# A cross-attention and mixture-of-experts kernel: softmax denominators by exp(-ln) on ScalarE with a Newton step, routing steps and scatters at other places

## The chip, the cores and the metric

The kernel runs on one core of a Trainium2 chip. The metric is the device time of one execution in microseconds (us). Five engines work side by side, each through its own queue in order: TensorE (PE in the profile, its weight loads PEld), VectorE (DVE), ScalarE (ACT), GpSimd (POOL) and SyncE (SP, which here only starts DMAs). They wait for each other through semaphores alone.

## The reference, cut to what matters

```python
# x: 4 batches x 1024 rows x 256, ctx: 4 x 154 x 256, 16 heads of 16
q, k, v = heads(layernorm(x) @ Wq.T), heads(ctx @ Wk.T), heads(ctx @ Wv.T)
q, k = layernorm16(q) * 0.5, layernorm16(k)
x = x + softmax(q @ k.T) @ v @ Wp.T + bp
h = layernorm(x)
scores = sigmoid(h @ W_gate_router)                 # 8 experts
sel = top_k(scores + expert_bias, 2)                # weights: their scores, normalised
out = silu(h @ Wg_s) * (h @ Wu_s) @ Wd_s            # shared expert, all rows
out += sum over the 2 of w * (silu(h @ Wg[e]) * (h @ Wu[e]) @ Wd[e])
return x + out
```

## The kernel before, in words

The program is written out by hand, one queue per engine; nothing is reordered by a scheduler. After a start of some 55 us (weights, keys, values, the first three pieces of queries) the attention loop runs over 32 units. A unit is 512 rows and 4 heads; four units (`g`) make a block `n` of 512 rows, and two units, an even and an odd one, make one of 16 **pair steps** (`u // 2`, here 0 to 15). A **piece** is 256 rows (16 of them, `PIECES`).

In each unit PE makes the scores (`scores`), then the weighted values and the denominators of the unit before (`weighted`, into `bankV` and `bankD`), then the scores of the last 26 context rows (`rest_scores`); ACT takes the exponentials, four chunks and the rest chunk (`exps`). In the even unit of a pair step PE goes on with the transpose of finished rows (`turned_out`, which waits for `XR`), the query projection of a later piece (`project`), and the router logits (`routed_out`); in the odd unit with the output projection of a finished piece (`out_project`) and the transpose of queries (`turned_queries`).

DVE, in the odd unit: `queries` (scale to `nq`, cast to the f16 high half, subtract for the low half), `added` (residual and layernorm moments of the piece that `out_project` just made), then, in some pair steps, routing; in the next even unit `stats` (moments of a coming piece), `out_rows` (writes `XR`, the normalised rows), `norm` (reciprocal of `bankD`, two products into `OTT`), `spreads`, `out_logits`. `weighted` of the next odd unit waits for `norm`, since it overwrites the banks.

Routing is done in 4 groups of 1024 rows. Group `c` of 0 to 2 has its steps in the attention loop from pair step 6 + 4c on: `scored` and `chosen(0)` (odd unit), `chosen(1)` (even unit of the next pair step), `counted` (its odd unit), and, after PE's `counts` into `bankR`, `places_of` (even unit of the one after). The next `out_project` overwrites `bankR` and waits for `placed`. The fourth group is routed inside the shared expert.

When a group is placed, POOL scatters its rows to `sorted_rows` in HBM, 16 indirect DMAs of 128 rows for each group; POOL also loads the pieces and adds the bias (`biased`). The shared expert follows the attention loop, 32 tiles in 8 fours; `f_gu` counts the tiles whose first product is made, `f_yd` those that are done. After the last group come 8 scatters of spare rows. Only when all 72 scatters have landed does SP load the sorted rows, and the 72 expert tiles begin; PE is their bound.

## Time and profile before

| | us |
|---|---|
| median of 3 runs | 641.84 (638.38 to 641.88) |
| the profiled execution | 640.1 |
| its span, first to last instruction | 638.3 |
| PE busy | 532.9 (83% of the span) |
| DVE busy | 397.3 (62%) |
| ACT busy | 214.7 (34%) |
| POOL busy | 245.0 (38%) |
| TensorE's granted clock, mean | 0.919 of full |

The busy shares are means over stages that differ: the start to about 55 us, the attention loop to 303, the shared expert to 420, the experts from 428 to about 625. A time in a row counts from the start of the span. A row's second number is the time from the first start to the last end of the instructions that it merges, and what stands in brackets is the idle time of the engine ahead of it and what ended it.

### The profile page before, as it was taken

The numbers are of one execution on the slowest core, as the hardware profiler recorded it, in microseconds if no ns is written. First come the engines' busy times: TensorE is split into PE (matmuls) and PEld (weight loads), VectorE is DVE, ScalarE is ACT, GpSimd is POOL, SyncE is SP. The second block draws the span as 40 slices with busy tenths as digits, with TensorE's granted clock in tenths as the row PEclk, the third lists the DMA queues.
The fourth block names the chain that finished last, engine by engine and source line by source line (L and its number), as shares of the span: only waits on it lengthen the run. The fifth ranks groups of instructions, "written<-read, shape, count | busy, mean of one in ns | idle before, by whom it ended". The sixth has DMA issues, their size and how long they took to land.

```text
span 638.3 us, 11285 instructions
## 1 busy us (share of the span) xinstructions
PE 532.9 (83%) x2964; PEld 329.5 (52%) x2965; DVE 397.3 (62%) x1096; ACT 214.7 (34%) x436; POOL 245.0 (38%) x218
## 2 busy tenths in 40 slices
PE   4756899998899788884857879959999999999990
PEld 3642345554454443433634546636767676767670
DVE  5876688889988886476515664424555555555550
ACT  0246766664567355540102101102222222222210
POOL 5353412111115713321630054623555646564634
PEclk9957999998899688877868999989999999999996
DMA  8904601110112201111521164343565656666544
GB/s 288 343 2 178 152 17 65 37 34 34 34 34 84 90 28 68 51 50 61 179 98 43 41 201 140 121 123 67 85 102 97 101 90 93 115 90 109 86 64 49
DMA packets 41751, 59.71 MB, mean 94 GB/s; under 512 B 6703, under 2 KB 32239, under 8 KB 41232
## 3 DMA queue, kind: packets, MB, share of 16 engines
q0 software_dynamic: 16256, 26.49, 20.4%
q1 hardware_dynamic: 25456, 32.75, 17.8%
q8 instruction: 18, 0.29, 0.2%
q14 instruction: 21, 0.17, 0.1%
HBM read 31.69 MB, written 29.52 MB: 96 GB/s over the span
## 4 chain that ended last, share of the span: by engine, by line
PE 55%; DVE 24%; DMA 7%; issue 7%; POOL 2%; ACT 1%; another core or an unknown queue 1%; POOLq 1%; SPq 1%; DVEq 0%; ACTq 0%
PE bankS L907 16%; PE bankS L923 11%; PE bankV L815 6%; DVE rec L1107 6%; DMA out<-VR,attn 5%; PE bankR L690 5%; PE bankQ L690 2%; PE bankV L819 2%; PE bankQ L914 2%; DVE xstat L1010 1%; PE bankR L914 1%; PE bankS L802 1%; DVE ostat L1117 1%; DVE OTT L1109 1%; DVE X L1115 1%
## 5 line engine op out<-in xcount | busy, mean ns | idle before, releaser
L517 POOL DMA_INDIRECT out<-VR,attn x72 | 111.2, 1544 | 99.0 <-DVE VR L1332 46.1
L462 POOL DMA_INDIRECT sorted_rows<-XR,route x64 | 63.0, 984 | 121.3 <-PE bankS L907 55.0
L907 PE MATMUL bankS<-experts,scores_in 128*128 x288 | 105.2, 498 | 1.6 <-issue 0.6
L664 ACT ACTIVATE scores_in<-bankS 128x192 f32<-128x192 f32 x104 | 34.2, 331 | 188.3 <-PE bankS L907 163.1
L598 ACT ACTIVATE attn<-bankS,bias 128x512 f32<-128x512 f32 x128 | 80.0, 683 | 20.1 <-PE bankS L790 18.3
L1312 DVE TENSOR_TENSOR scores_in<-scores_in,bankS 128x192 f32<-128x192 f32 x104 | 36.4, 354 | 80.9 <-ACT scores_in L664 75.1
L923 PE MATMUL bankS<-experts,scores_in 96*128 x288 | 74.4, 380 | 0.4 <-DVE scores_in L1318 0.4
L815 PE MATMUL bankV<-attn,VS 128*32 128x512 f32 x256 | 66.9, 648 | 6.3 <-DVE OTT L1109 6.3
L907 PEld LDWEIGHTS bankS<-experts,scores_in 128*128 128x128 f32 x288 | 52.5, 192 | 34.0 <-issue 9.7
L817 PE MATMUL bankD<-attn,ON 128*32 128x512 f32 x256 | 66.9, 648 | 0.0
L1107 DVE RECIPROCAL rec<-bankD 128x512 f32<-128x512 f32 x16 | 53.6, 3353 | 5.5 <-PE bankD L821 5.4
L398 POOL DMA_DIRECT2D x_in<-in_xT x13 | 9.6, 737 | 119.5 <-PE bankQ L690 118.5
L923 PEld LDWEIGHTS bankS<-experts,scores_in 96*128 96x128 f32 x288 | 48.9, 190 | 4.9 <-issue 1.0
L1332 DVE TENSOR_TENSOR VR<-bankS,attn 128x256 f32<-128x256 f32 x72 | 30.6, 425 | 30.5 <-PE bankS L923 15.0
L907 PE MATMUL bankS<-wgus_sb,scores_in 128*128 128x384 f32 x128 | 47.4, 504 | 0.0
L923 PE MATMUL bankS<-wds_sb,scores_in 96*128 96x256 f32 x128 | 35.7, 412 | 5.1 <-DVE scores_in L1318 3.7
L815 PEld LDWEIGHTS bankV<-attn,VS 128*32 128x32 f32 x256 | 12.8, 115 | 43.2 <-issue 31.1
L690 PE MATMUL bankQ<-wq_sb,x_in 128*128 128x256 f32 x112 | 33.5, 453 | 0.0
L819 PE MATMUL bankV<-attn,VR 128*32 128x512 f32 x128 | 33.3, 599 | 0.0
L821 PE MATMUL bankD<-attn,OR 128*32 128x512 f32 x128 | 33.3, 599 | 0.0
L914 PE MATMUL bankQ<-id,scores_in 128*96 128x128 f32 x104 | 20.4, 279 | 14.1 <-DVE scores_in L1312 11.8
L907 PEld LDWEIGHTS bankS<-wgus_sb,scores_in 128*128 128x128 f32 x128 | 24.2, 196 | 12.0 <-issue 0.9
(238 smaller groups left out, 868.6 us busy)
## 6 DMA issues: line engine op xcount, KB each, us to landing
VS<-sorted_rows SPq DMA_DIRECT2D x72, 130.0 KB
x_cols<-X2T SPq DMA_DIRECT2D x16, 256.0 KB, 2.0
scores_in<-x_cols SPq DMA_DIRECT2D x16, 256.0 KB
out<-X POOLq DMA_DIRECT2D x8, 512.0 KB
x_in<-in_xT POOLq DMA_DIRECT2D x15, 256.0 KB, 3.9
experts<-in_wgu SPq DMA_DIRECT2D x2, 1536.0 KB, 9.1
X<-in_x SPq DMA_DIRECT2D x1, 2048.0 KB, 16.0
experts<-in_wd SPq DMA_DIRECT2D x2, 768.0 KB, 16.0
```

Of the source, the lines that this page charges most:

```text
L462: pool.indirect_dma_start(sorted_rows.rearrange("s p r -> (s p) r"), bass.IndirectOffsetOnAxis(ap=index, axis=0), rows, None, bounds_check ...
L517: pool.indirect_dma_start(out, bass.IndirectOffsetOnAxis(ap=dest[:, i:i + 1], axis=0), y_out[:, i % 4], None, bounds_check=B * N + SPARE - ...
L598: act.activation(Pb[:, u % 2, c, :], bankS[:, c % GH, :], ACT.Exp, bias=bias[:, b, GH * g + c:GH * g + c + 1] if c < GH else biasR[:, b, g ...
L690: last = pe.matmul(bank[:, t * width:(t + 1) * width], columns(t, k), weights[:, k, :], start=(k == 0), stop=(k == KC - 1))
L815: pe.matmul(bankV[v_at:v_at + 32, :], VS[:, b, GH * g + 2 * c + a_, :], Pb[:, u % 2, 2 * c + a_, :], start=(a_ == 0), stop=False)
L817: pe.matmul(bankD[d_at:d_at + 32, :], ON[:, a_, :], Pb[:, u % 2, 2 * c + a_, :], start=(a_ == 0), stop=False)
L819: pe.matmul(bankV[v_at:v_at + 32, :], VR[:, b, g, 32 * c:32 * c + 32], Pb[:, u % 2, GH, :], start=False, stop=True)
L907: last = pe.matmul(gate_bank(k)[:, 0:2 * F], x_col[:, k, c * P:(c + 1) * P], rhs, start=(c == 0), stop=(c == KC - 1))
L914: last = pe.transpose((bankQ, bankR)[k % 2][0:FP, c * P:(c + 1) * P], h_in[:, k % 2, c * FP:(c + 1) * FP], id32[:, :])
L923: last = pe.matmul(down_bank(k), h_col[0:FP, k, c * P:(c + 1) * P], rhs, start=(c == 0), stop=(c == FC - 1))
L1107: link(dve.reciprocal(rec[:, :], bankD[:, :]))
L1312: dve.tensor_tensor(h_in[:, k % 2], act_g[:, k], gate_bank(k)[:, F:2 * F], ALU.mult).then_inc(f_h[kind], 1)
```

## The change: what it does

**Denominators.** The reciprocal on DVE is replaced. ACT takes `Ln` of `bankD` and then `Exp` of its negative into `rec[:, 0]` (`denominators`), in its queue ahead of the rest chunk's exponential of the even unit. DVE makes one Newton step from that: a product with `bankD`, then a `scalar_tensor_tensor`. The two products into `OTT` stay, with a sign. `OTT` becomes three halves in turn in place of two blocks of two.

**Queries.** The cast to the f16 high half moves from DVE to ACT (`high`), in the loop behind the second chunk's exponential of the odd unit; DVE waits for it ahead of the subtraction.

**Routing.** `chosen(1)` moves from the even unit to the odd unit of the same pair step, ahead of `counted`. `places_of` is cut in two: `sums_of`, two instructions, which read `bankR`, stay in the even unit; the other nine move behind `added` of the odd unit. `out_project` now waits for the two (`r_based`).

**Scatters.** Those of group 0 wait for units (`pv_ready`), those of group 2 for tiles of the shared expert (`f_gu` of at least j), and those of group 3 for `f_gu` of at least 16 + j in place of 12 + j; the stores of finished rows (`set_out`) stand behind other scatters.

```diff
                     for j in range(4 * (m - PIECES + 5), 4 * (m - PIECES + 6)):
+                        pool.wait_ge(pv_ready, UNITS // 2 + 2 + j // 2)
                         scattered(0, j)
...
             for j in range(2 * PT):
+                pool.wait_ge(f_gu["s"], j)
                 scattered(2, j)
...
             for j in range(2 * PT):
-                pool.wait_ge(f_gu["s"], min(TILES, 12 + j))
+                pool.wait_ge(f_gu["s"], min(TILES, 16 + j))
                 scattered(3, j)
-                if j in (0, 1, 3, 7, 11, 15):
-                    set_out((0, 1, 3, 7, 11, 15).index(j))
+                if j in (0, 1, 2, 4, 8, 12):
+                    set_out((0, 1, 2, 4, 8, 12).index(j))
...
+            def high(n):
+
+                act.wait_ge(nq_ready, n + 1)
+                if n >= 1:
+                    act.wait_ge(qt_ready, n)
+                act.activation(qs[:, :, :, :, 0, :].rearrange("p t g j d -> p (t g j) d"),
+                               nq[:, :, :, :, :].rearrange("p t g j d -> p (t g j) d"), ACT.Copy).then_inc(q_hi, 1)
...
+            high(0)
             turned(1)
             turned(3)
             columns_out(0)
+            high(1)
...
+            def denominators(u):
+
+                act.wait_ge(pv_ready, u + 2)
+                if u >= 2:
+                    act.wait_ge(pv_norm, u)
+                act.activation(rec[:, 0], bankD[:, :], ACT.Ln).then_inc(d_log, 1)
+                act.wait_ge(d_log, u // 2 + 1)
+                act.activation(rec[:, 0], rec[:, 0], ACT.Exp, scale=-1.0).then_inc(d_rec, 1)
...
-                        exps(u, (2, 3, 4))
+                        exps(u, (2, 3))
+                        if u >= 2:
+                            denominators(u - 2)
+                        exps(u, (4,))
...
                         exps(u, (0,))
                         if pc < PIECES:
                             root(pc)
+                            exps(u, (1,))
+                            high(pc)
+                        else:
+                            exps(u, (1,))
...
-                        exps(u, (1, 2, 3, 4))
+                        exps(u, (2, 3, 4))
...
-                return times_two(bank, D, lambda t, k: OTT[:, n % 2, k, 256 * (m % 2) + t * P:256 * (m % 2) + (t + 1) * P], wp_sb)
+                return times_two(bank, D, lambda t, k: OTT[:, (2 * n + k) % 3, 256 * (m % 2) + t * P:256 * (m % 2) + (t + 1) * P], wp_sb)
...
-                                pe.wait_ge(placed, c + 1)
+                                pe.wait_ge(r_based, c + 1)
...
-            pe.wait_ge(placed, 3)
+            pe.wait_ge(r_based, 3)
...
-                link(dve.tensor_tensor(nq_h, q_bank(n).rearrange("p (h d) -> p h d", d=HD),
-                                       qr[:, n % 2].unsqueeze(2).to_broadcast([P, TT * H, HD]), ALU.mult))
-                if n >= 1:
-                    dve.wait_ge(qt_ready, n)
+                dve.tensor_tensor(nq_h, q_bank(n).rearrange("p (h d) -> p h d", d=HD),
+                                  qr[:, n % 2].unsqueeze(2).to_broadcast([P, TT * H, HD]), ALU.mult).then_inc(nq_ready, 1)
                 hi, lo = (qs[:, :, :, :, l, :].rearrange("p t g j d -> p (t g j) d") for l in range(2))
-                dve.tensor_copy(hi, nq_h).then_inc(q_hi, 1)
                 dve.wait_ge(q_hi, n + 1)
                 dve.tensor_tensor(lo, nq_h, hi, ALU.subtract).then_inc(qs_ready, 1)
...
-                if g == 0 and n >= 2:
-                    dve.wait_ge(y_ready, 2 * n - 2)
+                if u // 2 >= 3:
+                    dve.wait_ge(y_ready, 2 * ((u // 2 - 3) // 2) + 2)
                 dve.wait_ge(pv_ready, u + 2)
-                link(dve.reciprocal(rec[:, :], bankD[:, :]))
+                dve.wait_ge(d_rec, u // 2 + 1)
+                link(dve.tensor_tensor(rec[:, 1], bankD[:, :], rec[:, 0], ALU.mult))
+                link(dve.scalar_tensor_tensor(out=rec[:, 1], in0=rec[:, 1], scalar=-2.0, in1=rec[:, 0], op0=ALU.add, op1=ALU.mult))
                 for at in (0, GW):
-                    dve.tensor_tensor(OTT[at:at + GW, n % 2, g // 2, :], bankV[at:at + GW, :], rec[GW - at:2 * GW - at, :], ALU.mult).then_inc(pv_norm, 1)
+                    dve.scalar_tensor_tensor(out=OTT[at:at + GW, (u // 2) % 3, :], in0=bankV[at:at + GW, :], scalar=-1.0,
+                                             in1=rec[GW - at:2 * GW - at, 1], op0=ALU.mult, op1=ALU.mult).then_inc(pv_norm, 1)
...
-            def places_of(c, bank):
+            def sums_of(c, bank):
 
                 dve.wait_ge(r_sum, c + 1)
                 link(dve.tensor_tensor(base, carry, bank[:, TT * E:TT * E + E], ALU.add))
-                link(dve.tensor_tensor(carry, carry, bank[:, TT * E + E:TT * E + 2 * E], ALU.add))
+                dve.tensor_tensor(carry, carry, bank[:, TT * E + E:TT * E + 2 * E], ALU.add).then_inc(r_based, 1)
+
+            def places_of(c):
+
+                dve.wait_ge(r_based, c + 1)
                 link(dve.tensor_tensor(slot, slot, of_e(base), ALU.add))
...
-                        c, step = divmod(u // 2 - 7, PP)
+                        c, step = divmod(u // 2 - 8, PP)
                         if c >= 0 and step == 0:
-                            chosen(1)
-                        if c >= 0 and step == 1:
-                            places_of(c, bankR)
+                            sums_of(c, bankR)
...
                         if c >= 0 and step == 1:
+                            chosen(1)
                             counted(c)
+                        if c >= 0 and step == 2:
+                            places_of(c)
...
-            places_of(2, bankR)
+            sums_of(2, bankR)
+            places_of(2)
```

DVE in pair step 8, odd unit, to the even unit of pair step 9, before (`X<-X,bankR` is `added`, `xstat` to `qeps` `stats`, `XR` `out_rows`, `rec` the reciprocal):

```order
L1115 TENSOR_TENSOR X<-X,bankR 128x512
L1117 BN_STATS ostat<-X 128x6 x2
L1120 BN_AGGR omv<-ostat 128x2 x2
L1122 TENSOR_SCALAR omv<-omv 128x2
L1010 BN_STATS xstat<-X 128x6 x2
L1013 BN_AGGR xmv<-xstat 128x2 x2
L1015 TENSOR_SCALAR qeps<-xmv 128x2
L1129 TENSOR_SCALAR XR<-X,omv,orr 128x256 x2
L1107 RECIPROCAL rec<-bankD 128x512
```

The same place in the changed kernel; the rows of `added` and the first three of `places_of` stand ahead of these:

```order
L1224 TENSOR_TENSOR route<-route 128x64
L1225 TENSOR_REDUCE route<-route 128x8
L1226 CAST route<-route 128x2x8
L1227 COPY XR<-route 128x8
L1228 COPY XR<-route 128x2x8
L1229 TENSOR_SCALAR XR<-route 128x8
L1044 BN_STATS xstat<-X 128x6 x2
L1047 BN_AGGR xmv<-xstat 128x2 x2
L1049 TENSOR_SCALAR qeps<-xmv 128x2
L1163 TENSOR_SCALAR XR<-X,omv,orr 128x256 x2
L1139 TENSOR_TENSOR rec<-bankD,rec 128x512
```

All nine remaining instructions of `places_of` now stand between `added` and `XR`; they stood ahead of `nq` in the even unit.

ACT in the even unit of pair step 3, before (`attn<-bankS` are the exponentials, `oln` and `orr` the layernorm's root, `X2T` the transposed rows' way to SBUF, `nq` the squares):

```order
L598 ACTIVATE attn<-bankS,bias 128x512 x2
L603 ACTIVATE oln<-omv 128x2
L605 ACTIVATE orr<-oln 128x2
L598 ACTIVATE attn<-bankS,bias 128x512 x2
L598 ACTIVATE attn<-bankS,biasR 128x512
L611 ACTIVATE X2T<-bankR 128x512
L528 ACTIVATE nq<-bankQ 128x512
```

The same in the changed kernel:

```order
L615 ACTIVATE attn<-bankS,bias 128x512 x2
L629 ACTIVATE oln<-omv 128x2
L631 ACTIVATE orr<-oln 128x2
L615 ACTIVATE attn<-bankS,bias 128x512 x2
L623 ACTIVATE rec<-bankD 128x512
L625 ACTIVATE rec<-rec 128x512
L615 ACTIVATE attn<-bankS,biasR 128x512
L637 ACTIVATE X2T<-bankR 128x512
L534 ACTIVATE nq<-bankQ 128x512
```

The two instructions on `rec` now stand ahead of the rest chunk's exponential, and so ahead of `X2T`.

POOL at the end of group 3, before, with what each waits for (`s_gu` is `f_gu`, `s_yd` is `f_yd`):

```order
L462 DMA sorted_rows<-XR,route 33792x260 [waits s_gu] x4
L456 DMA out<-X 128x4x256 [waits s_yd]
L462 DMA sorted_rows<-attn 33792x260 [waits t_in,spares]
L462 DMA sorted_rows<-attn 33792x260 x7
L456 DMA out<-X 128x4x256 [waits s_yd] x2
```

The same in the changed kernel:

```order
L460 DMA out<-X 128x4x256 [waits s_yd]
L466 DMA sorted_rows<-XR,route 33792x260 [waits s_gu] x3
L466 DMA sorted_rows<-attn 33792x260 [waits t_in,spares]
L466 DMA sorted_rows<-attn 33792x260 x7
L460 DMA out<-X 128x4x256 [waits s_yd] x2
```

The last three scatters of the group, which now wait for the tiles 29 to 31 of `f_gu`, stand straight ahead of the eight spare ones.

## Rows read from the trace of the kernel before

**Rows 1.** Waits of PE, 60 to 310 us: waiter, released by, us, times, longest.

```profile
PE bankR L697 <- DVE XR L1129: 20.9, 6, 7.5
PE bankV L815 <- DVE OTT L1109: 6.3, 10, 1.5
```

**Rows 2.** Timeline of all engines, one full pair step: start, us, engine, line, tiles, count.

```profile
119.74 0.60 PE L697 MATMUL bankR<-id,XR 128*128 128x128 f32 x4
...
126.79 1.89 PE L690 MATMUL bankR<-wp_sb,OTT 128*128 128x256 f32 x8
...
131.58 1.25 ACT L598 ACTIVATE attn<-bankS,bias 128x512 f32<-128x512 f32 x2
...
132.51 3.35 DVE L1107 RECIPROCAL rec<-bankD 128x512 f32<-128x512 f32 x1
...
135.89 1.41 DVE L1109 TENSOR_TENSOR OTT<-bankV,rec 64x512 f32<-64x512 f32 x2
...
136.63 0.62 PE L815 MATMUL bankV<-attn,VS 128*32 128x512 f32 x2 [0.21 <-DVE OTT L1109]
```

**Rows 3.** Timeline of PE at the pair steps with routing.

```profile
165.69 1.11 PE L697 MATMUL bankR<-id,XR 128*128 128x128 f32 x4 [2.15 <-DVE XR L1129]
...
174.96 1.97 PE L690 MATMUL bankR<-wp_sb,OTT 128*128 128x256 f32 x8 [0.19 <-issue]
...
211.17 1.12 PE L697 MATMUL bankR<-id,XR 128*128 128x128 f32 x4 [4.00 <-DVE XR L1129]
...
222.34 1.89 PE L690 MATMUL bankR<-wp_sb,OTT 128*128 128x256 f32 x8
...
230.85 1.12 PE L697 MATMUL bankR<-id,XR 128*128 128x128 f32 x4 [2.38 <-DVE XR L1129]
```

**Rows 4.** Timeline of DVE, routing steps of group 0 that the change moves.

```profile
155.40 0.21 DVE L1151 TENSOR_REDUCE route<-route 128x8 f32<-128x64 f32 x1
...
156.93 0.22 DVE L1157 TENSOR_REDUCE route<-route 128x8 f32<-128x64 f32 x1
...
172.76 0.23 DVE L1184 TENSOR_TENSOR route<-route 128x64 f32<-128x64 f32 x1
...
174.68 0.17 DVE L1191 TENSOR_SCALAR XR<-route 128x8 f32<-128x8 f32 x1
```

**Rows 5.** Timeline before the attention loop, DVE and POOL.

```profile
36.99 2.16 DVE L1039 CAST qs<-nq 128x512 f16<-128x512 f32 x1
...
50.39 4.83 POOL L439 COPY scores_in<-scores_in 32x1024 f16<-32x1024 f16 x4
50.72 1.40 DVE L1041 TENSOR_TENSOR qs<-nq,qs 128x512 f16<-128x512 f32 x1
```

**Rows 6.** First four tiles of the shared expert: scatters (groups by line), then timelines.

```profile
L462 POOL DMA_INDIRECT sorted_rows<-XR,route x16 | 15.6, 975 | 21.9 <-DVE XR L1191 17.4 <-issue 4.6
...
316.87 1.46 PE L907 MATMUL bankS<-wgus_sb,scores_in 128*128 128x384 f32 x4
...
329.72 2.08 PE L923 MATMUL bankS<-wds_sb,scores_in 96*128 96x256 f32 x4 [2.88 <-DVE scores_in L1318]
...
322.08 0.33 ACT L664 ACTIVATE scores_in<-bankS 128x192 f32<-128x192 f32 x1 [5.76 <-remote]
...
312.28 10.11 SPq L354 DMA_DIRECT2D scores_in<-x_cols  x2
```

**Rows 7.** Timelines of PE and POOL at the end of the shared expert.

```profile
402.63 1.46 PE L907 MATMUL bankS<-wgus_sb,scores_in 128*128 128x384 f32 x4
...
412.27 1.46 PE L907 MATMUL bankS<-wgus_sb,scores_in 128*128 128x384 f32 x4
...
427.62 1.11 PE L893 MATMUL bankD<-id,VS 128*128 128x128 f32 x4 [3.50 <-DMA VS<-sorted_rows]
...
404.89 0.97 POOL L462 DMA_INDIRECT sorted_rows<-XR,route  x1 [0.54 <-issue]
...
415.93 0.98 POOL L462 DMA_INDIRECT sorted_rows<-attn  x1 [0.30 <-issue]
```

More of the change, by code:

```diff
@@ L134, in build @@
         x_in = sb("x_in", [P, 2, KC, TT * P])
-        OTT = sb("OTT", [P, 2, KC, QH])
-        rec = sb("rec", [P, QH])
+        OTT = sb("OTT", [P, 3, QH])
+        rec = sb("rec", [P, 2, QH])
         xstat = sb("xstat", [P, EARLY * TT, 6])
@@ L165, in build @@
         c_x, = views(XR[:, :, :].rearrange("p t r -> p (t r)"), (KC, (KT + B) * P))
-        early_x = [x_in[:, 0], x_in[:, 1], OTT[:, 0].rearrange("p k t -> p (k t)")[:, 0:KC * TT * P].rearrange("p (k t) -> p k t", k=KC)]
+        early_x = [x_in[:, 0], x_in[:, 1], OTT[:, 0, 0:KC * TT * P].rearrange("p (k t) -> p k t", k=KC)]
         wgu_sb, wd_sb = views(experts[:, :], (KC, E, 2 * F), (FC, E, D))
@@ L235, in build @@
         q_hi = sem("q_hi")
+        nq_ready = sem("nq_ready")
         act_q = sem("act_q")
@@ L241, in build @@
         pv_norm = sem("pv_norm")
+        d_log = sem("d_log")
+        d_rec = sem("d_rec")
         bias_done = sem("bias_done")
@@ L254, in build @@
         placed = sem("placed")
+        r_based = sem("r_based")
         spares = sem("spares")
@@ L586, in _ @@
             turned(7)
+            high(2)
             columns_out(2)
@@ L642, in _ @@
             out_root(LATE - 1)
+            denominators(UNITS - 2)
             out_columns(LATE - 1)
@@ L1360, in _ @@
             shared(2)
-            places_of(PARTS - 1, late_bank[0])
+            sums_of(PARTS - 1, late_bank[0])
+            places_of(PARTS - 1)
             spare_rows()
```

## The prediction

> **What bounds the kernel now.** I read the waits of PE first, since PE is busy 83% of the span, and of the attention loop alone, since most edits lie there [rows 1]. Two waits matter. Ahead of the transpose of finished rows PE waits for `XR`: 20.9 us in six waits, the longest 7.5. Ahead of `weighted` it waits for `OTT`, which is the wait for `norm`: 6.3 us in ten, the longest 1.5. So all that faster denominators can take from PE's own waits is 6.3 us, and what makes `XR` later is paid in full.
>
> The timeline of a full pair step without routing says why [rows 2]. PE goes from the transposed rows at 119.74 to `out_project` at 126.79, 7.05 us, and its wait for `OTT` is 0.21 us per step of some 13. There is nothing to win in such a step. The reciprocal takes 3.35 us there and begins when the second pair of exponentials on ACT ends (131.58 + 1.25 = 132.8, against 132.51).
>
> The steps with routing are others [rows 3]. `added` follows `out_project` at once, routing follows `added`, then come the moments, then `XR`: all in DVE's order, so each routing instruction in an odd unit delays `XR` by its own time. PE waits there 2.15 us (165.69, behind `counted`), 4.00 (211.17, behind `scored` and `chosen(0)` and among scatters) and 2.38 (230.85). Such a wait costs twice. From 211.17 to the next `out_project` at 222.34 PE needs 11.17 us where the quiet step needs 7.05: 4.1 more: the four transposes take 1.12 in place of 0.60, the lower of the clock's two levels (1.2 in place of 2.4 GHz), and it stays so for a while. From 165.69 to 174.96 it is 9.27, of which 0.3 are the two matmuls of `counts` and 0.19 a wait: 1.7 more.
>
> In the shared expert I read the first four tiles [rows 6]. 16 scatters go out back to back there (975 ns each). PE makes the fourth tile's first product at 316.87, in 1.46 us, and yet ACT starts on it at 322.08 after 5.76 us of idling, released by a source that the profile can't name; and SP's two loads, the first waiting for tile count 2 and the second for 4, spread over 10.11 us from 312.28, to 322.4. Two engines saw PE's count some 3.8 us late. The last product of the four then begins at 329.72, behind another wait of 2.88, and takes 2.08 at the lower clock. So what is left of this four at 312.28 takes 19.5 us; a whole four takes 9.64 later (402.63 to 412.27) [rows 7].
>
> At the end [rows 7] the last scatter of group 3 starts at 404.89, waiting for tile count 27, whose product begins at 402.63; the last spare one starts at 415.93; PE gets its first two expert tiles at 427.62, after waiting 3.50 us for sorted rows.
>
> **The change part by part.** The sum is made against the profiled execution, 640.1 us; the median of the three is 641.84, 1.7 above, and the forecast is moved by that.
>
> *Start.* The high half of the first piece took 2.16 us on DVE beside POOL's work [rows 5], on the path to the first transposes. On ACT it is no trace row; two exponentials of the same 512 columns take 1.25 [rows 2], so some 0.6 each. The subtraction then comes earlier and may meet POOL itself: it took 1.40 once [rows 5] where two `OTT` products of 512 columns take 1.41, 0.7 each [rows 2]. Gain 0.4 to 1.4, taken 1.0.
>
> *Denominators.* New chain: `Ln` 0.7 and `Exp` 0.6 on ACT, product 0.7 and Newton step 0.7 on DVE, with four handovers of 0.03: 2.8 against 3.35 [rows 2]. That is 0.5 shorter where ACT can begin when DVE did; in the quiet step it begins 0.3 later. Behind them in ACT's queue stand the rest chunk and `X2T`, 1.3 us later than now, and PE's router logits wait for `X2T`: I reckon 0.3 us per step, about the wait for `OTT` that goes. `high` on ACT comes 0.3 us after the cast's time in the first pair steps, where the query transposes are waited for. DVE is freed by some 2 us in each pair step, but in the routing steps `XR` stands ahead of `norm`, so none of it reaches PE there. Bounds: 5 of the 6.3 won, or 0.3 lost in each of 13 steps, 4; taken 1 us won.
>
> *Routing.* `chosen(1)` is seven instructions, 155.40 to 157.15, 1.8 us [rows 4]; it stood ahead of `queries`, not of `XR`, and now stands ahead of `XR` in pair steps 7 and 11: 3.6. In step 15 DVE is late by the same 1.8, but there `norm` stands ahead of `XR` and is 2 us shorter: nothing. The nine of `places_of` take 172.76 to 174.85, 2.1 [rows 4], and now delay `XR` behind step 8; behind step 12 no moments of a coming piece stand ahead of `XR` any more, and I take it as covered by that. In return `out_project` no longer waits for `placed`, 0.19 [rows 3], and `queries` come earlier, 0.4 in each of two steps as an estimate from that row. 3.6 + 2.1 - 0.8 = 4.9, bounds 3 and 6.8 (if step 12 isn't covered).
>
> *Clock.* The waits of steps 7 and 11 go from 2.15 and 2.38 to about 4, the length that cost 4.1 more against 1.7 [rows 3]: 2.4 each. Step 8 gets a new one of 2: 1.7. Together 6.5; nothing if the half rate does not last longer. Taken 5.5, since two of the three have a like row.
>
> *Scatters of group 2.* Spread over 16 tiles, four or five in place of 16 stand in the first four. If the late counts come from the burst, the 3.8 us, the 2.88 and the half rate of the last products go: 19.5 less 9.64 is 9.9, and with the half rate of what follows up to 11. Low bound 0, if they come from elsewhere. Taken 9.
>
> *Scatters of group 0* are held back from the eleventh on; the first ten have their counts when POOL gets there. Nothing taken.
>
> *Scatters of group 3.* The last one waits for count 31 in place of 27. Its product begins at 412.27 against 402.63: 9.64 later; one store of rows (0.8) no longer stands behind it. The eight spare scatters follow it 1.28 us apart as now (404.89 to 415.93 less the store, in eight), and everything behind the last landing moves along, with PE idle: 8.8 later [rows 7]. Bounds 8 and 11 (two stores of rows then fall among the loads of sorted rows). No work covers it: PE has nothing but the shared expert ahead of the experts, and already waits there.
>
> Sum: -1.0 - 1.0 + 4.9 + 5.5 - 9.0 + 8.8 = +8.2; 641.84 + 8.2 = 650.
>
> **The rivals.** *The burst was not the cause.* Nothing shows what the unnamed source is, and nine scatters in a row from 404.89 to 416.9 [rows 7] leave the pace of the fours as it is. Then the first four stay as they are: 8.2 + 9 = +17, 659.
>
> *Not slower: bursts cost more than I credit.* The longest wait inside the loop, 4.00 at 211.17, stands among twelve scatters close together. If pacing shortens it to the 2.15 of its like (1.9, and 2.4 of clock), if the first four win all 11, and the lengthened waits cost no clock beyond 2: -1 - 1 + 4.9 + 2 - 11 - 4.3 + 8.8 = -1.6, 640. It decides from a relief of 15 us on. Against it: the first ten scatters of group 0 go out as before.
>
> *Newton's step behind POOL.* It reads two operands from SBUF, as does the subtraction that took 1.40 beside POOL's copies [rows 5]. If one POOL instruction holds it in each of 13 steps for 0.7, of which 0.4 is spare, 4 us; with `XR` steps untouched, +12, 654. Against it: POOL would have to be at work in the same 0.7 us of every step. The Trainium skill (SBUF - State Buffer, "SBUF: two separate sides") states that a DVE operation with two SBUF inputs and a GpSimd operation that reads SBUF lock each other out whole; the row of 1.40 agrees with that, and by this rule the price is this rival's 12 in place of 8.2.
>
> *The change doesn't do what it says* where ACT reaches `Ln` so late that `OTT` comes no earlier; that is within the bounds above.
>
> **How the numbers follow.** Chances: forecast 0.47, burst not the cause 0.15, not slower 0.32, Newton 0.06. A difference of under 1%, 6.4 us, is about what a measurement of this kernel can't tell from none. The forecast lies 1.8 above that line: 0.31 of its chance slower, 0.16 the same. Slower: 0.31 + 0.14 + 0.05 = 0.50; the not-slower case splits 0.20 the same and 0.12 faster; same: 0.16 + 0.20 + 0.02 = 0.38. The range reaches from 2 us below the not-slower case, 638, to the case without relief, 659.
>
> **What would show it.** In the changed kernel's profile: PE's wait for `XR` ahead of the transposes grows from 20.9 to about 26, with waits near 4 in the even units of steps 8 and 12 and a new one near 2 in step 9; the wait for `OTT` shrinks to under 4; the wait for `X2T` grows past 4. The first four of the shared expert take 11 to 13 us. The last spare scatter starts some 12 us after the product of tile 31 begins, and PE's wait for sorted rows ahead of the experts grows by 8 to 10 us. The forecast is wrong if `XR` waits don't grow, if the first four still take 20, or if the experts start no later behind the shared expert's end than now.

## The result, and the profile after

The changed kernel takes 649.73 us (median of 10 runs, 645.88 to 651.51) against 638.69 (10 runs, 636.74 to 641.88): a ratio of 1.0162, 95% interval 1.0135 to 1.0190, or 10.3 us slower. The forecast was 8.2 slower, 650. In the profiled execution the span grew from 638.3 to 647.9 us and the mean granted clock fell from 0.919 to 0.901.

The waits of PE over the attention loop answer to [rows 1]: waiter, released by, us, times, longest.

```profile
PE bankR L731 <- DVE XR L1163: 27.3, 8, 7.3
PE bankR L724 <- ACT X2T L637: 3.2, 3, 1.7
PE bankV L849 <- DVE OTT L1142: 1.7, 2, 0.8
```

The wait for `OTT` went from 6.3 to 1.7, as wanted, and the wait for `XR` from 20.9 in six to 27.3 in eight. PE's timeline shows where (answers to [rows 3]):

```profile
166.72 1.12 PE L731 MATMUL bankR<-id,XR 128*128 128x128 f32 x4 [4.19 <-DVE XR L1163]
...
179.82 1.89 PE L724 MATMUL bankR<-wp_sb,OTT 128*128 128x256 f32 x8
...
187.68 0.66 PE L731 MATMUL bankR<-id,XR 128*128 128x128 f32 x4 [1.72 <-DVE XR L1163]
...
217.75 1.12 PE L731 MATMUL bankR<-id,XR 128*128 128x128 f32 x4 [4.14 <-DVE XR L1163]
...
228.81 1.89 PE L724 MATMUL bankR<-wp_sb,OTT 128*128 128x256 f32 x8
...
239.37 1.12 PE L731 MATMUL bankR<-id,XR 128*128 128x128 f32 x4 [4.43 <-DVE XR L1163]
...
255.51 0.66 PE L731 MATMUL bankR<-id,XR 128*128 128x128 f32 x4 [0.62 <-DVE XR L1163]
...
308.02 1.12 PE L731 MATMUL bankR<-id,XR 128*128 128x128 f32 x4 [7.32 <-DVE XR L1163]
```

Four of the six waits are about as long as before (2.87 and 2.03 in both; 4.14 here, 4.00 there; the last of the loop 7.32 in place of 7.53). The waits behind the moved second choice went from 2.15 to 4.19 and from 2.38 to 4.43, and the moved places made two new ones, 1.72 and 0.62. From the first `out_project` (86.97; 87.78 before) to the last transposes of the loop (308.02; 298.57 before) the loop takes 221.05 us in place of 210.79: 10.3 longer.

The denominators in a quiet step (answers to [rows 2]):

```profile
118.87 0.59 ACT L623 ACTIVATE rec<-bankD 128x512 f32<-128x512 f32 x1
118.91 0.60 PE L731 MATMUL bankR<-id,XR 128*128 128x128 f32 x4
...
120.26 0.69 DVE L1139 TENSOR_TENSOR rec<-bankD,rec 128x512 f32<-128x512 f32 x1 [1.51 <-ACT rec L625]
...
121.71 1.41 DVE L1142 SCALAR_TENSOR_TENSOR OTT<-bankV,rec 64x512 f32<-64x512 f32 x2
```

From PE's transposes at 118.91 to the end of the two products (121.71 + 1.41 = 123.12) it is 4.21; before, from the transposes at 132.75 to 137.30, 4.55. The chain is 0.34 shorter, and a full step still takes 13.0 us.

The first four tiles of the shared expert (answers to [rows 6]):

```profile
317.43 2.74 PE L941 MATMUL bankS<-wgus_sb,scores_in 128*128 128x384 f32 x8
...
322.75 2.77 PE L941 MATMUL bankS<-wgus_sb,scores_in 128*128 128x384 f32 x4
...
331.04 0.60 PE L731 MATMUL bankV<-id,XR 128*128 128x128 f32 x4
...
328.07 0.33 ACT L698 ACTIVATE scores_in<-bankS 128x192 f32<-128x192 f32 x1 [2.19 <-PE bankS L941]
```

They take 13.6 us, from 317.43 to 331.04, in place of 22.1 (309.51 to 331.58). ACT's idling of 5.76 ahead of the fourth tile is 2.19, and its releaser has a name.

The end of the shared expert (answers to [rows 7]):

```profile
413.41 1.46 PE L941 MATMUL bankS<-wgus_sb,scores_in 128*128 128x384 f32 x4
...
434.14 1.09 PE L927 MATMUL bankV<-id,VS 128*128 128x128 f32 x4 [13.72 <-DMA VS<-sorted_rows]
437.62 1.11 PE L927 MATMUL bankD<-id,VS 128*128 128x128 f32 x4 [2.39 <-DMA VS<-sorted_rows]
...
415.79 0.97 POOL L466 DMA_INDIRECT sorted_rows<-XR,route  x1 [0.53 <-issue]
...
426.00 0.97 POOL L466 DMA_INDIRECT sorted_rows<-attn  x1 [0.30 <-issue]
```

The last scatter of group 3 starts at 415.79 (404.89 before), the last spare one at 426.00 (415.93), 12.6 behind the start of the product that it hangs on. PE's two waits for sorted rows come to 16.1 us in place of 6.1.

So the loop lost 10.3, the first four won 8.5, the end lost about 10.

### The profile page after: what moved, and what is told of

Read it like the earlier page. It is cut to its first block, busy times and chain, and to the rows that moved or that the text cites. A ratio compares the mean times of both kernels' runs of the same rounds, so it can differ in the third digit from the quotient of the medians.

```text
span 647.9 us, 11356 instructions
## 1 busy us (share of the span) xinstructions
PE 539.0 (83%) x2964; PEld 332.8 (51%) x2965; DVE 356.9 (55%) x1096; ACT 240.4 (37%) x484; POOL 244.2 (38%) x218
## 3 DMA queue, kind: packets, MB, share of 16 engines
q0 software_dynamic: 16256, 26.49, 20.1%
## 4 chain that ended last, share of the span: by engine, by line
PE 63%; DVE 16%; DMA 7%; issue 6%; ACT 4%; POOL 2%; POOLq 1%; SPq 1%; DVEq 0%; ACTq 0%
PE bankS L941 17%; PE bankS L957 12%; PE bankV L849 7%; PE bankR L724 6%; PE bankQ L724 5%; DMA out<-VR,attn 5%; PE bankV L853 3%; PE bankS L824 2%; PE bankS L836 2%; PE bankQ L948 2%; ACT attn L615 2%; PE bankR L948 2%; PE bankR L731 1%; PE bankD L927 1%; DMA experts<-in_wq 1%
## 5 line engine op out<-in xcount | busy, mean ns | idle before, releaser
L849 PE MATMUL bankV<-attn,VS 128*32 128x512 f32 x256 | 68.9, 664 | 1.7 <-DVE OTT L1142 1.7
L851 PE MATMUL bankD<-attn,ON 128*32 128x512 f32 x256 | 68.9, 664 | 0.0
L941 PE MATMUL bankS<-wgus_sb,scores_in 128*128 128x384 f32 x128 | 49.6, 523 | 0.0
L724 PE MATMUL bankQ<-wq_sb,x_in 128*128 128x256 f32 x112 | 34.9, 468 | 0.0
L957 PE MATMUL bankS<-wds_sb,scores_in 96*128 96x256 f32 x128 | 34.2, 401 | 0.0
L731 PE MATMUL bankR<-id,XR 128*128 128x128 f32 x56 | 10.9, 329 | 27.3 <-DVE XR L1163 27.3
L948 PE MATMUL bankQ<-id,scores_in 128*96 128x128 f32 x104 | 20.9, 284 | 14.7 <-DVE scores_in L1352 14.4
## 6 DMA issues: line engine op xcount, KB each, us to landing
experts<-in_wd SPq DMA_DIRECT2D x2, 768.0 KB, 15.8
```

The costliest lines, as they stand in the source:

```text
L724: last = pe.matmul(bank[:, t * width:(t + 1) * width], columns(t, k), weights[:, k, :], start=(k == 0), stop=(k == KC - 1))
L849: pe.matmul(bankV[v_at:v_at + 32, :], VS[:, b, GH * g + 2 * c + a_, :], Pb[:, u % 2, 2 * c + a_, :], start=(a_ == 0), stop=False)
L851: pe.matmul(bankD[d_at:d_at + 32, :], ON[:, a_, :], Pb[:, u % 2, 2 * c + a_, :], start=(a_ == 0), stop=False)
L941: last = pe.matmul(gate_bank(k)[:, 0:2 * F], x_col[:, k, c * P:(c + 1) * P], rhs, start=(c == 0), stop=(c == KC - 1))
L948: last = pe.transpose((bankQ, bankR)[k % 2][0:FP, c * P:(c + 1) * P], h_in[:, k % 2, c * FP:(c + 1) * FP], id32[:, :])
L957: last = pe.matmul(down_bank(k), h_col[0:FP, k, c * P:(c + 1) * P], rhs, start=(c == 0), stop=(c == FC - 1))
```

## The experiments

Twelve kernels, in three rounds of four (1 to 4, 5 to 8, 9 to 12), each with a median of 4 to 10 runs; the ratio is against runs of the kernel before on the same chip (638.67, 639.38 and 637.52 in the three rounds), and "loop" is the time from the first `out_project` to the last transposes in the one profiled execution.

| kernel | median us | ratio (95%) | loop us |
|---|---|---|---|
| before | 638.69 | 1 | 210.8 |
| changed | 649.73 | 1.0162 (1.0135 to 1.0190) | 221.1 |
| 1 last group early | 641.15 | 1.0047 (1.0009 to 1.0085) | 221.3 |
| 2 routing back | 633.32 | 0.9914 (0.9877 to 0.9952) | 203.4 |
| 3 both back | 626.17 | 0.9828 (0.9747 to 0.9910) | 202.2 |
| 4 burst back | 656.76 | 1.0299 (1.0209 to 1.0389) | 221.4 |
| 5 burst alone undone | 629.55 | 0.9844 (0.9771 to 0.9917) | 211.0 |
| 6 choice moved | 637.95 | 0.9952 (0.9906 to 0.9999) | 218.9 |
| 7 places moved | 626.78 | 0.9807 (0.9733 to 0.9880) | 206.2 |
| 8 routing in gaps | 621.02 | 0.9717 (0.9645 to 0.9789) | 195.8 |
| 9 gaps, earlier end | 618.40 | 0.9718 (0.9668 to 0.9768) | 198.5 |
| 10 high halves back | 624.56 | 0.9806 (0.9766 to 0.9846) | 204.2 |
| 11 as 3, again | 622.74 | 0.9793 (0.9750 to 0.9836) | 200.4 |
| 12 two per tile | 628.73 | 0.9879 (0.9839 to 0.9920) | 207.8 |

How much a loop differs from one execution to the next is seen where the code up to its end is the same: 210.8, 211.0 and 207.8 (before, 5, 12), 221.1, 221.3 and 221.4 (changed, 1, 4), 203.4, 202.2 and 200.4 (2, 3, 11), 195.8 and 198.5 (8, 9). Differences of loops under some 3 us are therefore not read as an effect of the code.

**1. The last group's pacing undone.** In the changed kernel:

```diff
-                pool.wait_ge(f_gu["s"], min(TILES, 16 + j))
+                pool.wait_ge(f_gu["s"], min(TILES, 12 + j))
...
-                if j in (0, 1, 2, 4, 8, 12):
+                if j in (0, 1, 3, 7, 11, 15):
```

> The changed kernel with the pacing of the scatters of group 3 as it was (tile counts 12 to 27, stores of rows behind scatters 0, 1, 3, 7, 11, 15). Theory: the last scatter's tile count sets when the experts start, so PE's wait for sorted rows of 13.72 + 2.39 us falls back to about 3.5 and the time falls from 649.7 by 8.8 to 10, to about 640. Rival (the experts wait for something else that is as late, tile tables or the stores of rows): the time falls by less than 3, to 647 or more.

641.15: 1.15% or 7.3 us below the changed kernel by the ratios, 8.6 by the medians. PE's waits for sorted rows are back at 4.8 us (waits of PE, 340 to 450 us):

```profile
PE bankV L927 <- DMA VS<-sorted_rows: 3.2, 1, 3.2
PE bankD L927 <- DMA VS<-sorted_rows: 1.6, 1, 1.6
```

The rival would have left them. The term stands; by the ratios it is a little below the 8.8 to 10 expected.

**2. The routing undone.** The second choice and the places return to the even units:

```diff
-                        c, step = divmod(u // 2 - 8, PP)
+                        c, step = divmod(u // 2 - 7, PP)
                         if c >= 0 and step == 0:
+                            chosen(1)
+                        if c >= 0 and step == 1:
                             sums_of(c, bankR)
+                            places_of(c)
...
                         if c >= 0 and step == 1:
-                            chosen(1)
                             counted(c)
-                        if c >= 0 and step == 2:
-                            places_of(c)
```

> The changed kernel with the second choice back in the even unit behind norm and the places back in the even unit behind the sums; denominators, queries and scatters stay changed. Theory: the routing ahead of the output rows is what lengthens the waits for XR (27.3 us in eight waits) and with them the half rate behind them: the waits fall to about 21, the loop ends 8 to 10 us earlier, the time is 640 to 642. Rival (the loop is longer by Newton's step and the high halves, through POOL's port or ACT's queue): the loop stays within 3 us of 308, the time is 647 or more.

633.32: 2.48% or 15.8 us below the changed kernel. The direction is the theory's, the size is not: it is one and a half times to twice the 8 to 10 expected. The loop is 17.7 shorter, and 7.4 shorter than before. Of the 17.7, the waits for `XR` are 8.1 (27.3 against 19.2), and 8.4 lie in two stretches behind such waits, from the transposes to the next `out_project` (step 8: 13.10 against 7.26; step 11: 11.06 against 8.48). Moving the routing cost more than the two kernels' difference shows, since the rest of the change won something in the loop that the moved routing ate.

**3 and 11. Both undone.**

> Both of the first two undone at once: what is left of the change are denominators, high halves, and the pacing of groups 0 and 2. Theory (the two losses lie one behind the other on PE's path and add): 630 to 632, faster than both kernels by 1 to 3%. Rival (they share a cover: whichever is later hides the other): 637 to 640, no better than either alone.

> The version with both losses undone, once more beside the others of this chip: its four times spread over 7 us, and the price of the places and of the denominators hangs on it. 624 to 627; with 621 the places cost 4 to 6 as their profile says, with 627 nothing.

626.17 and 622.74, ratios 0.9828 and 0.9793: faster than both kernels, and somewhat beyond what the theory said. Against the first experiment the routing again costs 14 to 16 us (1.0047 less 0.9828 or 0.9793), against the second the pacing of the last group 5.5 to 7.7 (0.9914 less the same two). The two losses add, within the intervals: undone one by one they give 23, together 21 to 24.

**4. The burst back.** The changed kernel without `pool.wait_ge(f_gu["s"], j)` ahead of `scattered(2, j)`.

> The changed kernel without the pacing of the scatters of group 2: sixteen of them go out back to back again in the first four tiles of the shared expert. Theory: the burst holds up PE's counts at the other engines, the first four tiles take about 22 us in place of 13.6 again, and the time rises by 7 to 9, to about 658. Rival (the first four are short for another reason, such as their later start): they stay below 15 us and the time stays within 2 us of 650.

656.76, 1.37% or 8.7 us above the changed kernel. The four tiles take 18.7 us (319.18 to 337.91), less than the 22 expected. PE and POOL in them:

```profile
319.18 2.74 PE L940 MATMUL bankS<-wgus_sb,scores_in 128*128 128x384 f32 x8
...
336.04 2.08 PE L956 MATMUL bankS<-wds_sb,scores_in 96*128 96x256 f32 x4 [3.99 <-issue]
...
317.69 0.97 POOL L466 DMA_INDIRECT sorted_rows<-XR,route  x1 [17.14 <-DVE XR L1228]
...
334.46 0.97 POOL L466 DMA_INDIRECT sorted_rows<-XR,route  x1 [0.30 <-issue]
```

The scatters begin 1.5 us ahead of the first tile here, 3.0 ahead of it before, so less of the four falls under their end. It is the last product that waits, 3.99 us up to 336.04: the scatter at 334.46 is the fourteenth in a row.

**5. The burst alone undone.** The kernel before, with that one wait added.

> The kernel before with one edit: the scatters of group 2 wait for the tile counts of the shared expert. Theory (the burst costs 7 to 8.5 us whatever stands ahead of it, and the loop stays as it was): 630 to 632; the version with both losses undone, at 626.2, then owes 4 to 6 us to denominators and high halves, which would be more than the 2 I gave them. Rival (denominators and high halves are worth nothing in the old order too): 626 to 628, level with that version. The loop's last output rows then come as late as before, near 298.6 against 291 with the new denominators.

629.55: 1.56% or 10.0 us faster from one line, with the loop as before (211.0). The four tiles take 11.8 us, and ACT gets the fourth tile's product in time (PE, then ACT):

```profile
310.02 2.74 PE L908 MATMUL bankS<-wgus_sb,scores_in 128*128 128x384 f32 x8
...
321.84 0.60 PE L698 MATMUL bankV<-id,XR 128*128 128x128 f32 x4
...
318.87 0.33 ACT L665 ACTIVATE scores_in<-bankS 128x192 f32<-128x192 f32 x1 [2.04 <-PE bankS L908]
```

The theory holds. The difference to experiments 3 and 11, 0.2 to 0.5% or 1 to 3 us, is within the intervals; the loops, 202.2 and 200.4 against 211.0, are 8.8 and 10.6 shorter. The loops say more than the times here because of which execution was profiled: that of experiment 5 took 632.59, its longest of four, that of experiment 3 took 622.80, its shortest.

**6 and 7. One half of the moved routing each**, on the version of experiment 3:

```diff
-                        c, step = divmod(u // 2 - 7, PP)
+                        c, step = divmod(u // 2 - 8, PP)
                         if c >= 0 and step == 0:
-                            chosen(1)
-                        if c >= 0 and step == 1:
                             sums_of(c, bankR)
                             places_of(c)
...
                         if c >= 0 and step == 1:
+                            chosen(1)
                             counted(c)
```

is the sixth, and the seventh

```diff
                             sums_of(c, bankR)
-                            places_of(c)
...
+                        if c >= 0 and step == 2:
+                            places_of(c)
```

> The version with both losses undone, with the second choice alone moved ahead of the output rows again. Theory (seven instructions of 1.8 us stand ahead of XR in steps 7 and 11, and the longer waits leave half rate behind them): two waits of 1.7 and 2.9 us go to about 4.2 and 4.4, with 2 to 4 us of half rate behind each: 626 plus 7 to 11. Rival (PE's position against the clock alone decides, and the moved choice costs its 3.6 at most): 626 plus 2 to 4.

> The version with both losses undone, with the places alone moved behind the output projection of the next step. Theory: nine instructions of 2.1 us stand ahead of XR in steps 9 and 13, new waits of 1.7 and 0.6 and little half rate: 626 plus 2 to 5. Rival (PE no longer waits for the places and the waits are covered): within 1 us of 626. If choice and places together come to less than 16, the rest is their sum's own (half rate behind one wait running into the next).

The choice costs 1.2 to 1.6% (against 0.9828 and 0.9793), 8 to 10 us. The loop of experiment 6 is 15 to 18 longer (218.9 against 200.4 to 203.4), but its executions spread over 9 us, from 631.56 to 640.33, and the profiled one, 639.94, lies near the upper end. The places cost nothing by the times (0.9807 lies between the two), although their profile has the new waits (1.72, 0.62, 1.07) and a loop 3 to 6 longer; the times can't tell 4 from nothing there. Choice and places together come to 8 to 10 by the times, less than the 14 to 16 of both at once; whether they strengthen each other stays open, as the times scatter by as much. So the choice is the expensive half, and its price is not in the wait alone. The windows below are PE's, each from the transposes behind a wait for `XR` to the next `out_project`: stretch, us, PE busy, mean granted clock, DMA share, GB/s; first the changed kernel, then experiment 11, then one window of experiment 12, whose loop is the kernel before's (behind a wait of 3.97).

```profile
166.72:179.82 13.10, 13.10 (x58) 0.53 0.12 42
217.75:228.81 11.06, 11.06 (x54) 0.60 0.13 48
239.37:248.76 9.39, 9.39 (x58) 0.77 0.07 28
```

```profile
164.97:172.22 7.25, 7.25 (x58) 1.00 0.22 76
209.28:217.76 8.48, 8.48 (x54) 0.80 0.17 62
```

```profile
211.61:219.74 8.13, 8.13 (x54) 0.83 0.27 98
```

The second window of each of the first two and the window of experiment 12 are the same step, 11, with the same matmuls (x54) behind nearly the same wait, 4.14, 4.20 and 3.97 us: 11.06 us at a mean clock of 0.60 against 8.48 at 0.80 and 8.13 at 0.83. The kernel before itself has 11.17 there, with the code of experiment 12. In experiment 6 three such waits lie in one execution, of 4.19, 4.15 and 4.36 us (all engines):

```profile
167.09:180.25 13.16, 13.16 (x58) 7.51 (x59) 7.93 (x21) 4.59 (x9) 2.00 (x2) 0.53 0.13 42
216.51:225.00 8.49, 8.49 (x54) 5.20 (x55) 5.07 (x10) 3.96 (x9) 1.26 (x2) 0.80 0.17 62
235.48:248.59 13.11, 13.11 (x59) 7.52 (x60) 7.19 (x21) 4.59 (x9) 0.00 (x0) 0.54 0.05 20
```

13.16, 8.49 and 13.11. The length of a wait does not set how long the lower of the two levels (1.2 in place of 2.4 GHz) lasts behind it. Of the windows above, only the one behind the short wait of experiment 11, 1.48 us, is at full clock throughout (7.25). Nor is the code alone what decides: experiments 3 and 11 are the same program, and in step 7, behind waits of 2.88 and 2.87, one has the lower level for a part of the stretch and the other has not (first 3, then 11):

```profile
148.97:157.46 8.49, 8.49 (x55) 0.80 0.19 64
```

```profile
149.59:156.40 6.81, 6.81 (x55) 1.00 0.23 79
```

**8. The routing out of the way.** On the version of experiment 3: scores and first choice move behind `norm` in the even unit, the second choice ahead of `added`, the counts behind the output rows.

```diff
                             out_rows(m)
+                        c, step = divmod(u // 2 - 8, PP)
+                        if c >= 0 and step == 0:
+                            counted(c)
...
                         if c >= 0 and step == 0:
-                            chosen(1)
+                            scored(c)
+                            chosen(0)
...
+                        c, step = divmod(u // 2 - 7, PP)
+                        if c >= 0 and step == 0:
+                            chosen(1)
                         if m >= 0:
                             added(m)
-                        c, step = divmod(u // 2 - 6, PP)
-                        if c >= 0 and step == 0:
-                            scored(c)
-                            chosen(0)
-                        if c >= 0 and step == 1:
-                            counted(c)
...
+            counted(2)
```

> The version with both losses undone, with the routing taken from ahead of the output rows altogether: scores and first choice behind norm in the even unit, second choice between the queries and the output projection's result, counts behind the output rows. Theory (what stands between that result and the output rows is paid by PE in full, with half rate on top): the waits for XR fall from 18.6 us to under 14, the half rate behind them goes, and the time falls by 4 to 8, to 618 to 622. Rival (the routing then delays norm and the queries as much, and PE waits for those): within 2 us of 626, or slower.

621.02, ratio 0.9717: by the ratios 5 to 7 us below experiments 3 and 11, with intervals that overlap, and 18 us below the kernel before. The waits of PE, 60 to 312 us, show both theory and rival at work:

```profile
PE bankQ L771 <- DVE qs L1072: 10.1, 6, 2.7
PE bankR L731 <- DVE XR L1163: 6.0, 3, 5.1
```

The waits for `XR` fall from 18.6 to 6.0, far below the 14 expected; the queries take 10.1 in place of 2.1, and the wait for `OTT` 4.0 in place of 1.7. The stretches behind the transposes of steps 8, 11 and 12 are at a granted clock of 1.00. The loop is 195.8 here and 198.5 in experiment 9, against 200.4 to 203.4. A part of the new waits has a cause that the loop of the changed kernel doesn't show: in this order two Newton steps and two subtractions of the queries run beside POOL's addition of the bias, and DVE is held until that is done (DVE, then POOL):

```profile
165.88 2.03 DVE L1140 SCALAR_TENSOR_TENSOR rec<-rec 128x512 f32<-128x512 f32 x1
166.08 1.28 POOL L448 TENSOR_TENSOR X<-X,bp_sb 128x512 f32<-128x512 f32 x1
```

The Newton step takes 2.03 here and 1.06 at 208.50, 0.69 elsewhere; the subtraction 1.29 and 1.98, 0.69 elsewhere in the loop. Each of the four ends 0.55 to 0.57 us after POOL's instruction.

**9. The end earlier still.** On experiment 8, `min(TILES, 12 + j)` becomes `min(TILES, 10 + j)`.

> The version with the routing in the gaps, its scatters of group 3 two tile counts earlier still (10 to 25). Theory (the last scatters set the start of the experts until PE has no wait left there): PE's waits of 3.1 and 2.8 us for sorted rows shrink by 3 to 5 together, the time falls from 621.0 to 616 to 618. Rival (the six scatters that then follow group 2 in a row behind tile 15 hold up the tiles as the sixteen did, or the rows come no earlier since the spare ones are behind the tables): 620 to 622.

618.40, and the same ratio as experiment 8 (0.9718). PE's waits for sorted rows are 3.9 and 1.4, 5.3 where they were 5.9, and not the 3 to 5 less that the theory wanted. Nothing that can be measured: the rival; which of its two reasons holds is open. These two versions are the fastest of the study, 2.8% below the kernel before and 4.4% below the changed one.

**10. The high halves back on DVE**, on experiment 3.

> The version with both losses undone, with the high halves of the queries back on DVE; of the change the denominators and the pacing of groups 0 and 2 are left. Theory (the shorter norm ahead of output rows and queries is what brings the 3 to 8 us that the loop is shorter than with the burst alone undone; the high halves bring nothing, in the loop or at the start): within 2 us of the next run. Rival (the high halves bring it, since DVE's queries and moments come earlier): 3 to 6 slower than the next run. At the start, from PE's first transposes to the first rest scores: 20.1 to 20.4 us with the halves on ACT, 20.4 before; without them 20.4 or more.

624.56, 0.13% above experiment 11, no difference that the intervals show. So the high halves are worth less than the times can show here. What is left of the change's own gain in the loop belongs to the denominators or to the pacing of group 0, which no run undid by itself. In the profile the halves do show, in step 8: with them back on DVE PE waits 2.16 for `XR` and the stretch behind takes 8.93 at a granted clock of 0.81. In experiment 11 PE's idle time of that step comes in three pieces:

```profile
158.54 0.62 PE L771 MATMUL bankQ<-id,qs 128*128 128x128 f16 x8 [0.25 <-DVE qs L1072]
159.63 0.61 PE L824 MATMUL bankS<-attn,scores_in 32*128 32x512 f16 x8 [0.47 <-ACT attn L615]
...
164.97 0.66 PE L731 MATMUL bankR<-id,XR 128*128 128x128 f32 x4 [1.48 <-DVE XR L1163]
```

`XR` comes no earlier (8.57 us from `out_project` to the transposes, 8.51 in experiment 10 and in the kernel before), and the idle time is 2.20 in all, but the stretch behind takes 7.25 at 1.00. From PE's first transposes to the first rest scores it is 21.07 us here, 20.44 in the kernel before, 20.07 in the changed one, and 20.2 to 20.4 in the nine others with the halves on ACT.

**12. Two scatters per tile**, on the kernel before (`pool.wait_ge(f_gu["s"], j // 2)`).

> The kernel before with the scatters of group 2 paced two per tile count, so eight in the first four tiles in place of sixteen, and in pairs. Theory (what is paid is in proportion to the scatters that go out in the first four tiles): half of the 9 us is won, 634 to 635. Rival (it takes a long row of scatters to hold up the counts): as with one per tile, 629 to 631.

628.73, ratio 0.9879: as good as one per tile (0.9844) within the intervals. Two per tile is nearly back to back: ten scatters, not eight, went out by the end of the four tiles, the last eight in a row. The tiles take 13.7 us, with one wait of 1.49:

```profile
305.22 2.74 PE L908 MATMUL bankS<-wgus_sb,scores_in 128*128 128x384 f32 x8
...
317.94 1.13 PE L924 MATMUL bankS<-wds_sb,scores_in 96*128 96x256 f32 x4 [1.49 <-issue]
318.91 0.60 PE L698 MATMUL bankV<-id,XR 128*128 128x128 f32 x4
...
307.48 0.97 POOL L462 DMA_INDIRECT sorted_rows<-XR,route  x1 [1.37 <-PE bankS L908]
...
316.44 0.97 POOL L462 DMA_INDIRECT sorted_rows<-XR,route  x1 [0.30 <-issue]
```

In experiment 5, with five scatters by then, the tiles take 10.3 less than in the kernel before with its sixteen. A cost in proportion would put 10.3 x 5 / 11 = 4.7 of it back; 1.9 is back. The end of a long row costs more than its beginning, as the rival had it.

## Why the prediction came out, and where it was off

The sign, the size of the whole and the places were right. By its own steps, with differences of ratios times 638.7 us:

| step | forecast | measured |
|---|---|---|
| start | -1.0 | -0.3 (profiles) |
| denominators | -1.0 | -1 to -3 (times, with group 0's pacing), more in the loop |
| routing and clock | +4.9 + 5.5 = 10.4 | +14 to +16 |
| scatters of group 2 | -9.0 | -8.7 undone, -10.0 alone |
| scatters of group 3 | +8.8 | +7.3, +5.5 to +7.7 |
| sum; the whole change | +8.2 | +10.3 |

*Start.* The 0.95 us by which the first rest scores come earlier is mostly not the change's: PE's first transposes are themselves 0.58 earlier (34.26 against 34.84), and in experiments 1 and 4, whose code is the same up to there, they come at 35.49 and 35.41. What is left, from the transposes on, is some 0.3: 20.1 to 20.4 in the ten kernels with the halves on ACT, 20.4 to 20.7 in the three with the old code (before, 5, 12). The reason that it is not more stands in the prediction: the subtraction now meets POOL.

```profile
37.06 1.76 DVE L1072 TENSOR_TENSOR qs<-nq,qs 128x512 f16<-128x512 f32 x1 [0.70 <-ACT qs L549]
...
33.09 5.18 POOL L420 TENSOR_TENSOR experts<-experts 128x1280 f16<-128x1280 f32 x2 [5.17 <-ACT experts L586]
```

It took 1.76, and 0.69 in most other places.

*Denominators.* The wait for `OTT` fell by 4.6 and the quiet step stayed at 13.0, as reckoned. What the step missed is what comes where the routing is not in the way: with the old order of the routing the loop takes 200.4 to 204.2 us (experiments 2, 3, 10 and 11) where the old denominators have 207.8 to 211.0 (before, 5 and 12), 3.6 to 10.6 shorter. 1.95 of this is the last wait for `XR`, 5.58 in place of 7.53, since `norm` stands ahead of the output rows there and is shorter by that; in the changed kernel the moved second choice takes it back (7.32). Most of the rest is clock, and not all of it is the change's. In step 8 the stretch from the transposes to `out_project` is 7.25 in experiment 11 in place of 9.27, but 8.93 with the halves back on DVE, so that most of this is the halves' and not the denominators'. In step 11 it is 8.48 in place of 11.17, but 8.13 in experiment 12 with the old denominators, so that this can't be put down to the change. The prediction's sentence "so none of it reaches PE there" holds for the wait for `XR` in step 8; it is the half rate behind the wait that was forgotten. How much of all this shows in the time stays open: 1 to 3 us by medians that scatter by as much.

*Routing.* The waits grew as worked out: 2.04 and 2.05 where 1.8 was reckoned, 1.72 where 2.1 was, and 0.62 in the step that I took as covered. *Clock.* This is the step that failed in size, and in its rule. "About 4, the length that cost 4.1 more" took one row for a price by length; against a quiet 7.05 the same length costs from 1.4 to 6.1 us (8.49 and 13.16 in experiment 6). In the two kernels themselves it came to 3.8 more in step 8 and to next to nothing in steps 9 and 12, below the 5.5; against the version with the old order, which is what the move really displaced, routing and clock together cost 14 to 16. The error of this term and that of the denominators lie in opposite directions and nearly cancel in the sum. That the sum came within some 2 us is luck to that extent.

*Group 2.* The unnamed source was the burst: with it spread, ACT's wait, the 2.88 and the half rate of the last products are gone, and one line on the kernel before brings 10. The first four came out at 13.6, above the 11 to 13; the first product of their third tile still ran at half rate (2.77 at 322.75, 1.46 in experiment 5). *Group 3.* As worked out; PE's wait grew by 10.0, and undoing it brought 5.5 to 7.7 in the time, below the 8.8.

*Rivals.* "The burst was not the cause" falls with experiments 4, 5 and 12. "Bursts cost more than I credit" needed 15 us of relief; the burst gave 9 to 10, and the wait of 4.00 at group 0's scatters stayed at 4.14. *Newton's step behind POOL* falls, for this kernel, with the step's own durations (count, then ns: least, median, most):

```profile
L1140 DVE SCALAR_TENSOR_TENSOR rec<-rec x16: 691/692/741, 69.8 to 305.1; 128x512 f32<-128x512 f32 x16
```

None of the sixteen was held for 0.7, since none of them ran beside POOL's addition of the bias in the loop; in experiment 8, where two did, they were. The Trainium skill (SBUF — State Buffer, "SBUF: two separate sides") says that a DVE operation with two SBUF inputs and a GpSimd operation that reads SBUF shut each other out; the subtraction's 1.76 beside POOL's work agrees, and so do the 2.03 and 1.06 of experiment 8. So the prediction's rival named a real cost, and it was the order of the instructions that kept it away.

Of the signs named, two failed: the wait for `X2T` ended at 3.2, not past 4, and the first four took 13.6, not 11 to 13.

## What to carry to other kernels

An instruction put on an engine between one stage's result and the next stage's input costs its own time at the engine that waits, and more if that engine's clock falls; the same instruction between two waits of its own engine can cost less, as experiment 8 showed, so move work by where its engine idles, not by how short it is. Pacing transfers by a consumer's progress won in the middle of a stage here and lost at its end, where the last transfer sets when the next stage starts. And a change of five parts that comes out 1.6% slower can hold a part that is worth 1.6% alone; time the parts.

## What the runs showed of the hardware

Behind waits of 4.0 to 4.4 us, TensorE stayed at the lower level for very different stretches, from the transposes to the next `out_project`: in step 8 13.1 to 13.3 us (mean granted clock 0.53), in step 11 8.1 to 8.5 or 11.1 to 11.3 (0.80 to 0.83 or 0.58 to 0.60), in step 12 9.4 or 13.1 (0.77 or 0.54). One program gave 8.49 at 0.80 and 6.81 at 1.00 behind the same wait of 2.9 in two executions (step 7 of experiments 3 and 11), and 2.2 us of idle time in step 8 left 8.93 at 0.81 behind it when it came at once and 7.25 at 1.00 when it came in pieces of 0.25, 0.47 and 1.48. What decides it is open; no run here varied it by itself.

A row of scatters from POOL, 1.28 us apart, leaves the other engines alone at first and then, as the traces read, holds up what they see of each other's counts: 1.49 us at the end of a row of eight (experiment 12), 3.99 under the twelfth to fourteenth of sixteen (experiment 4), and in the kernel before 5.76 up to the thirteenth and 2.88 right behind the last of another sixteen. Where the counts are held was not tried.

A DVE instruction with two SBUF inputs that ran beside POOL's addition of the bias ended 0.55 to 0.57 us after POOL's did, and took up to 2.03 us in place of 0.69 (experiment 8).
